# Local softmax: one biased exponential for each head out of PSUM on ScalarE, with its sum

## The edit

ScalarE takes the exponential of each of the 16 heads straight from the scores in PSUM, with the negated maximum as bias and the sum of the result as a second output; the 16 stand in four groups of four among its copies. VectorE writes the maximum negated, and its subtraction and its sum are gone. The factor QK_SCALE goes into the rotary tables of q. The scores' PSUM bank is free for the next tile after the last exponential instead of after the subtraction, and the reciprocal of the sums stands later in VectorE's slot.

```diff
-                    pe.wait_ge(sub_done, T)
+                    pe.wait_ge(exp_done, H * T)
...
-            def exps(T):
-                act.wait_ge(sub_done, T + 1)
-                nc.scalar.activation(P[:, T % 2], P[:, T % 2], ACT.Exp, scale=QK_SCALE).then_inc(exp_done, 1)
+            def exps(T, part):
+                if part == 0:
+                    act.wait_ge(max_done, T + 1)
+                    if T >= 2:
+                        act.wait_ge(pt_done, T - 1)
+                        act.wait_ge(rden_done, T - 1)
+                for h in range(4 * part, 4 * part + 4):
+                    nc.scalar.activation(P[:, T % 2, h, :], ps_s[:, h // 8, h % 8, :], ACT.Exp, bias=neg_max[:, T % 2, h:h + 1],
+                                         accum_out=den[:, T % 2, h:h + 1]).then_inc(exp_done, 1)
...
                     if is_tile(T + 1):
                         take_qkT(T + 1, j)
-                    if j == 1:
-                        if is_tile(T):
-                            exps(T)
-                        if gates is not None:
-                            take_xnT(gates)
+                    if j and is_tile(T):
+                        exps(T, j - 1)
+                    if j == 1 and gates is not None:
+                        take_xnT(gates)
                 if is_tile(T):
                     take_x(T)
+                    exps(T, 3)
...
             def maxima(T):
                 s = ps_s[:].rearrange("p e j k -> p (e j) k")
                 dve.wait_ge(s_full, T + 1)
-                nc.vector.tensor_reduce(ss_max[:], s, AX.X, ALU.max).then_inc(max_done, 1)
-                dve.wait_ge(max_done, T + 1)
                 if T >= 2:
-                    dve.wait_ge(pt_done, T - 1)
-                nc.vector.tensor_tensor(P[:, T % 2], s, each(ss_max[:]).broadcast_to([128, H, 2 * W]), ALU.subtract).then_inc(sub_done, 1)
+                    dve.wait_ge(exp_done, H * (T - 1))
+                nc.vector.tensor_reduce(neg_max[:, T % 2], s, AX.X, ALU.max, negate=True).then_inc(max_done, 1)
 
             def sums(T):
-                dve.wait_ge(exp_done, T + 1)
-                nc.vector.tensor_reduce(den[:], P[:, T % 2], AX.X, ALU.add).then_inc(den_done, 1)
-                dve.wait_ge(den_done, T + 1)
-                nc.vector.reciprocal(rden[:, T % 2], den[:]).then_inc(rden_done, 1)
+                dve.wait_ge(exp_done, H * (T + 1))
+                if T >= 2:
+                    dve.wait_ge(norm_done, T - 1)
+                nc.vector.reciprocal(rden[:, T % 2], den[:, T % 2]).then_inc(rden_done, 1)
...
-                if is_tile(T):
-                    sums(T)
...
                 if is_tile(T + 3):
                     times_cos(T + 3)
+                if is_tile(T):
+                    sums(T)
+                if is_tile(T + 3):
                     add_sin(T + 3)
...
-    tab = np.stack([cos * scale, cos * inv, sin * scale, sin * inv], 1).astype(f)
+    tab = np.stack([cos * scale * f(QK_SCALE), cos * inv, sin * scale * f(QK_SCALE), sin * inv], 1).astype(f)
```

More of the change, by code:

```diff
@@ L747, in local_layers @@
         P = sb("Pl", [128, 2, H, 2 * W])
-        ss_max = sb("ss_max", [128, H])
-        den = sb("den", [128, H])
+        neg_max = sb("neg_max", [128, 2, H])
+        den = sb("den", [128, 2, H])
         rden = sb("rden_l", [128, 2, H])
@@ L776, in local_layers @@
         tab_made, cos_done, sin_done, sum_done, rot_done = (sem(n) for n in ("tab_made", "cos_done", "sin_done", "rope_summed", "rot_done"))
-        s_full, max_done, sub_done, exp_done = sem("scores_done"), sem("max_done"), sem("sub_done"), sem("exp_done")
-        den_done, rden_done, norm_done, pt_done = sem("den_done"), sem("rden_done"), sem("p_normalised"), sem("pt_done")
+        s_full, max_done, exp_done = sem("scores_done"), sem("max_done"), sem("exp_done")
+        rden_done, norm_done, pt_done = sem("rden_done"), sem("p_normalised"), sem("pt_done")
         st_done, mv_done, var_done, rstd_done = sem("stats_done"), sem("mv_done"), sem("var_done"), sem("rstd_done")
@@ L1063, in ffn_in @@
                 if final:
-                    pe.wait_ge(sub_done, NTILE)
+                    pe.wait_ge(exp_done, H * NTILE)
                 ps = keep.ps_2[:, 1, :] if final else bank_f("ln", it)
```

## The computation

```python
def attn_layer(x, Wqkv, qs, ksc, Wo):
    q, k, v = split_heads(x @ Wqkv)                     # 16 heads of 64
    q = l2norm(q) * qs;  k = l2norm(k) * ksc
    q = q * cos * scale + rotate_half(q) * sin * scale  # rotary
    k = k * cos / scale + rotate_half(k) * sin / scale
    sim = einsum('bhwie,bhwje->bhwij', windows(q), look_back(windows(k))) * QK_SCALE   # 8.0; 32 x 64
    sim = where(mask, -big, sim)
    return merge(softmax(sim) @ look_back(windows(v))) @ Wo
for i in range(6):
    x = attn_layer(shift_tokens(x), ...) + x
    x = ffn_layer(shift_tokens(x), ...) + x             # layer norm, GELU gate, 341 wide
```

## Baseline

| | before |
|---|---|
| time, median of 3 runs | 2018.8 us (2008.97 to 2021.75) |
| profiled execution: time, span | 2014.12 us, 2012.1 us |
| busy, TensorE matmul | 1817.6 us (90%) |
| busy, VectorE | 1720.7 us (86%), 1743 instructions |
| busy, GpSimd | 1452.5 us (72%) |
| busy, ScalarE | 1284.0 us (64%), 2226 instructions |
| chain that ended last | PE 48%, POOL 17%, DVE 13%, ACT 9%, issue 9% |

### Its profile

How to read it: one execution, slowest core, us unless ns; L and a number is a source line. 1 busy time by engine, 2 the same in 40 slices (tenths; PEclk the granted TensorE clock), 3 DMA queues, 4 the chain that set the end, 5 groups by cost and what they waited for, 6 DMA issues and landing times.

```text
span 2012.1 us, 48059 instructions
## 1 busy us (share of the span) xinstructions
PE 1817.6 (90%) x20056; PEld 1040.8 (52%) x20152; DVE 1720.7 (86%) x1743; ACT 1284.0 (64%) x2226; POOL 1452.5 (72%) x627
## 2 busy tenths in 40 slices
PE   5999977578899999999999999999999999999986
PEld 2233323345555556555566556555565555555553
DVE  4788953899889999989999899998999989999964
ACT  0365645456676777677776777677767776777642
POOL 2111003999988788898887898889888988788731
PEclk7599989889999999999999999999999999999999
DMA  2111310000000000000000000000000000000000
GB/s 85 46 59 52 99 47 30 1 2 1 4 31 25 2 1 13 30 4 25 2 13 7 28 25 2 13 4 30 25 2 13 4 31 2 2 2 12 2 2 21
DMA packets 27134, 40.18 MB, mean 20 GB/s; under 512 B 4480, under 2 KB 19072, under 8 KB 26928
## 3 DMA queue, kind: packets, MB, share of 16 engines
q1 hardware_dynamic: 26928, 37.20, 5.9%
HBM read 32.80 MB, written 4.39 MB: 18 GB/s over the span
## 4 chain that ended last, share of the span: by engine, by line
PE 48%; POOL 17%; DVE 13%; ACT 9%; issue 9%; DMA 3%; SPq 1%; POOLq 0%; DVEq 0%; ACTq 0%
PE ps_o L1056 8%; POOL rn L908 7%; PE ps_g L1001 7%; POOL rsin L897 5%; PE ps_g L1044 4%; PE ps_g L1086 3%; PE ps_f L1090 3%; PE ps_s L1032 3%; PE ps_f L1096 3%; PE ps_g L1010 3%; DVE rcos L1347 3%; DVE rot L1361 3%; PE ps_o L360 3%; PE ps_s L343 3%; PE ps_g L338 3%
## 5 line engine op out<-in xcount | busy, mean ns | idle before, releaser
L908 POOL TENSOR_TENSOR rn<-sm,minus_half 128x32 f32<-128x32 f32 x96 | 583.5, 6078 | 8.0
L897 POOL TENSOR_TENSOR rsin<-qk,scaled_tab 128x1024 f32<-128x1024 f32 x192 | 457.3, 2403 | 0.0
L1001 PE MATMUL ps_g<-wqk,xs 128*128 128x512 f32 x768 | 417.0, 628 | 35.0 <-DMA wqk<-in_wqk 13.0
L1220 ACT COPY zT<-ps_g 128x512 f32<-128x512 f32 x384 | 197.1, 601 | 305.1 <-PE ps_g L1044 305.1
L1056 PE MATMUL ps_o<-zT,M 128*128 128x256 f32 x1536 | 353.9, 384 | 0.0
L1056 PEld LDWEIGHTS ps_o<-zT,M 128*128 128x128 f32 x1536 | 292.8, 192 | 73.1 <-issue 29.3
L913 POOL TENSOR_TENSOR Pl<-Pl,rden_l 128x1024 f32<-128x1024 f32 x96 | 184.4, 1920 | 178.6 <-DVE rcos L1354 162.5
L1010 PEld LDWEIGHTS ps_g<-ident,rot 128*128 128x128 f32 x1536 | 195.8, 144 | 214.6 <-issue 157.5
L1194 ACT COPY qk<-ps_g 128x512 f32<-128x512 f32 x384 | 227.9, 595 | 110.0 <-PE ps_g L1001 76.5
L1010 PE MATMUL ps_g<-ident,rot 128*128 128x128 f32 x1536 | 236.9, 279 | 6.2 <-DVE rot L1361 3.9
L1361 DVE TENSOR_TENSOR rot<-rcos,rn 128x2048 f32<-128x2048 f32 x96 | 235.9, 2457 | 6.3 <-POOL rn L908 6.3
(11 more groups left out here) (136 smaller groups left out, 2528.8 us busy)
## 6 DMA issues: line engine op xcount, KB each, us to landing
wqk<-in_wqk SPq DMA_DIRECT2D x24, 256.0 KB, 4.6
Q<-q_parts SPq DMA_DIRECT2D x48, 96.0 KB
K<-k_parts SPq DMA_DIRECT2D x48, 96.0 KB
wvT<-in_wvT SPq DMA_DIRECT2D x6, 512.0 KB, 3.3
wo<-in_wo SPq DMA_DIRECT2D x6, 512.0 KB, 4.3
scaled_tab<-in_tab SPq DMA_DIRECT2D x24, 128.0 KB, 2.1
w<-in_w SPq DMA_DIRECT2D x6, 341.0 KB, 3.0
q_parts<-part SPq DMA_DIRECT2D x4, 384.0 KB, 2.6
```

The source lines that it names most:

```text
L897: nc.gpsimd.tensor_tensor(r4[:, :, :, e, :], n4[:, :, :, 1 - e, :], sin[:, :, :, e, :].broadcast_to([128, 2, H, DH // 2]), ALU.mult).then_ ...
L908: nc.gpsimd.tensor_tensor(rn[:, T % 2], sm[:], keep.half[:, 0:2 * H], ALU.pow).then_inc(rn_done, 1)
L1001: nc.tensor.matmul(bank_g("qk", T, j)[:], xs[:, it % 2, W + 128 * t:W + 128 * t + 128], wqk[:, S * j:S * j + S], start=True, stop=True).th ...
```

## On the chip

Change in run time: +2.0%.

The changed kernel takes 2055.26 us (median of 4 runs, 2054.12 to 2057.86) against 2015.84 us before (now the median of 4 runs, of which three gave the 2018.8 above): 1.0199 times as long, with an interval of 1.0162 to 1.0236. The profiled execution's span is 2052.3 us, 40 us longer than the 2012.1 before; 2300 us had been forecast.

The account below looks back on a forecast made before the run. ScalarE was taken to bound the slot: 11.8 + 6.9 = 18.7 us, with about 0.9 us of waits near 19.6 against 16.6; 96 slots x 3.0 us add 288 us, giving 2300 us, between 2120 and 2460.

Parts of the forecast that it names:

- The price of one head: On ScalarE, a 64-column exponential with bias at 0.30 us plus 0.15 to 0.25 for its sum; 16 take about 8.0 us.
- ScalarE bounds the slot: In every slot, ScalarE's 11.8 us plus net 6.9 gives 18.7, beyond the present 16.6; 96 slots add 288 us.
- the case that it put at 1990 us: Sum nearly free, exponential 0.27 us: ScalarE's slot 15.0 us, under 16.6, and VectorE's relief shortens it 0.3; faster: chance 0.07.
- The 0.9 us of waits: ScalarE's waits that stay in a slot: for the first projected bank, for the maximum and around the gate slots.
- VectorE's relief could only give a few tenths of a microsecond a slot: VectorE loses 2.4 us a slot; with TensorE at 95%, the gain comes only from GpSimd's division starting sooner.
- The four-bank ring hands every delay to TensorE: ScalarE's delays reach TensorE through the four-bank ring, with the scores bank held until the last exponential; no separate size given.

## Review

### Why the prediction was wrong

The direction was right (slower), the size was not: 2300 us, at least 2120, was forecast, and 2055.3 was measured, against 2015.8 before. The main cause of the loss is ScalarE in one slot of four, the one with the GELU gates: the 3.7 us that the change adds there no longer fit, and the slot went from 16.9 to 18.5 us (27 of the 40 us). The other 14 us were lost in the first slots, where VectorE and GpSimd hold each other up more often.

**The price of one head: mis-sized.** The forecast put an exponential of 128x64 with bias at 0.30 us and its sum, which no row priced, at 0.15 to 0.25 more as a step that cannot overlap, 0.50 in all. From start to start the pair is 0.29 us; with the sum left out 0.20, so the sum is 0.09. The profile shows the pair as 0.39 and 0.28 us, but they overlap. The one large exponential that went had taken 0.96 us from start to start, so ScalarE's net is 16 x 0.29 - 0.96 = 3.7 us a slot, not 6.9; its busy time in four successive slots rose by 3.5 to 4.0 us each. By the table in the Trainium skill's "VectorE: DVE Perf Modes", section "The TRN2 errata", an estimate for an activation of 64 columns out of PSUM is (172 + 64) cycles at 1.2 GHz, 0.197 us; the run without sums agrees, with 0.20 from start to start.

**"ScalarE bounds the slot": wrong in three slots of four, because the sum went by the mean slot.** The forecast added the new work to ScalarE's mean of 11.8 us a slot and found 18.7 us, more than the 16.6 of a slot, hence 3 us lost in each of 96 slots. With the right price the same sum gives 11.8 - 1.1 + 4.6 = 15.3 us, which would have meant no loss at all, the case that it put at 1990 us. So the direction came out right by luck in part: an overpriced head stood in for a loss that the mean hides. The slots are not alike. Before the change ScalarE was busy 11.0, 9.8, 11.5 and 14.7 us in four successive slots, the last with the GELU gates. 3.7 us fit into the waits of the first three and not into the fourth: 18.4 us of work in a slot that had 16.9. It now lasts 18.5 us, and this is the main cause: 1.7 us a pass of four slots, 27 us from slot 9 to 87. The 0.9 us of waits that the forecast left to ScalarE in a slot were 0.1 there. With one large exponential in place of the 16 in the gate slots only, and with an idle reduction on VectorE against the second loss, the kernel took 2001.2 us, 0.7% less than before the change (ratio 0.9928, interval 0.9902 to 0.9953), with the 16 exponentials of the other slots in place; slots 9 to 87 took 1293.8 us, against 1329.6 with the idle reduction alone. With one large exponential in the other three slots instead, the kernel took 2038.1 us, with the gate slot still 18.7 us. Slots 9 to 87 gave back 13 us even so, so the work in the other slots is cheap but not free.

**"VectorE's relief could only give a few tenths of a microsecond a slot": in the first slots it cost 2 us each.** In slots 2 to 7 GpSimd sets the pace, busy all but 0.6 us of 115 before the change and of 129 after. Its instructions and VectorE's additions and multiplications from SBUF take turns, and each turn lost is about 2 us: two a slot before, three after, since the sum that was removed had stood between VectorE's long operations. The slots went from 16.4 to 18.4 us. A reduction of 1.2 us whose result nobody reads, put where the sum had stood, brought these slots back to 16.4 us and the time to 2041.5 us. These turns are what the Trainium skill's "SBUF — State Buffer", section "SBUF: two separate sides", says of the port pair that the two engines share: an exclusive lock for the whole instruction, taken also by a VectorE operation with two SBUF inputs against a GpSimd one that reads SBUF. The traces agree: `rot` has two inputs in SBUF and made GpSimd's sine product 2 us longer, while the transpose and the sum, with one, ran beside it before the change and left it at 4.64 us.

**"The four-bank ring hands every delay to TensorE": right in the gate slot.** TensorE goes round four PSUM banks, and waits there 0.48 us for a copy and 0.93 us for the gates, 20.8 us for the gates in the 22 gate slots together and none before. In the other three slots the delays mostly end in waits that ScalarE had: they last 48.4 us together, before and after. The scores' bank, now held until the last exponential, kept TensorE waiting once, for 4.9 us.

**Whether VectorE's relief hides some of ScalarE's cost: not settled.** With half of it taken back the later passes stayed at 66.98 us. With ScalarE's part alone and VectorE's old work whole, a pass took 67.28; but a head there cost 0.24 us and the loss fell partly in another slot, so the difference of 0.3 us a pass is no price.

What stays open: why in some passes every GpSimd instruction is long. With one large exponential in the gate slots nine of 21 passes of the profiled execution were so, without ScalarE's sums fifteen, with the idle reduction none. That a later GpSimd meets all three of VectorE's operations and then has no waits left to catch up with is argued, not shown.

### What to carry to other kernels

Where slots are unlike each other, add new work to each kind of slot and not to the mean: ScalarE at 64% of the span was at 87% in the one slot that then set the loss. Price small instructions from start to start in a timeline, not by their durations. Before removing work from an engine that takes turns with another, look at what that work kept apart.

### What the runs showed of the hardware

- A sum output on ScalarE is an instruction of its own in the trace (ACTIVATION_READ_ACCUMULATOR, 0.19 to 0.42 us recorded) but costs 0.09 us from start to start behind a 128x64 exponential.
- A 128x64 exponential with its sum takes 0.29 us out of PSUM with a bias from memory, and 0.24 us from SBUF without one.
- GpSimd's instructions of 0.30, 4.67 and 5.46 us lengthened to 2.3, 6.7 and 7.5 us beside VectorE operations of 2.25 us with two inputs in SBUF. Less work on another engine can go with a slower kernel: without the sums on ScalarE it took 2105.5 us against 2055.3 with them, with GpSimd's instructions at their long durations in fifteen of 21 passes.
